# Gate and up products of a sparse experts layer as three split terms

## The chip, the cores and the metric

The kernel runs on one core of one Trainium2 chip. The metric is the device time of one execution in microseconds. Before the change three runs took 2247.78, 2249.47 and 2263.73 us; the median is 2249.47.

## The reference

A decoder of four layers works on x of shape (4, 512, 128) in float32; each layer is self attention, cross attention and a feed-forward part. What matters here is the feed-forward part of the first layer: a router chooses two of eight experts for each of the 2048 tokens, and each expert is a gated unit with 512 hidden features.

```python
x = x + _L0_ffn_ref(_layernorm(x, axis=-1), L0_ffn_router_w, L0_ffn_gate_w, L0_ffn_up_w, L0_ffn_down_w)
# for a token x and each of its two experts e:
#   y_e = (silu(x @ gate_w[e].T) * (x @ up_w[e].T)) @ down_w[e].T      gate_w, up_w: (8, 512, 128), down_w: (8, 128, 512)
# the two y_e are added with the router's weights
```

## The kernel before, in words

The program is a row of blocks, each with its own instruction list for every engine; a barrier stands between blocks. The order of the work inside a block is written out by hand, and semaphores say who waits for whom. There is no scheduler.

The layer is one block (`sparse_block`, with kind "silu"). A second block of the same code, with kind "relu" and 256 hidden features, serves the third layer.

**The head.** VectorE ends the layer norm, TensorE turns the normed rows, ScalarE copies them out (L3352), and TensorE makes the router's logits (L3373). VectorE then runs one chain of dependent operations: softmax with one exponential on ScalarE (L2509), the two best experts of each token (L2461 to L2468), the place of each pair of token and expert in a list sorted by expert (`vector_slots`, L3144 to L3183), with two short products and 32 small ones on TensorE in between. GpSimd waits for the index (L3173).

**The loop.** The sorted list is worked off in 39 slots of 128 rows, each slot with one expert. GpSimd gathers a slot's rows by an indirect DMA (L3264) and scatters a slot's results, eight slots later in its list (L3270). TensorE does for slot s, in this order: turn the rows of s + 2 (`turn_rows`, L3381), gate and up of s + 1 (`hidden_part`, L3404 and L3405, fp32, 128x128 by 128x512, weights at a register's address), down of s − 1 (`down`, L3424, four products of 128x128) and turn the hidden rows of s (`turn_hidden`, L3413, four transposes). ScalarE copies out the turned rows (`take_rows`, L3326), applies tanh to the gate (L3341) and copies out the turned hidden rows (L3348). VectorE makes the hidden rows in two operations (L3284, L3289) and copies out the result (`take_result`, L3296). Turned rows go through one PSUM bank, results through another, so `turn_rows` waits until the rows ahead are taken, and `down` until the result ahead is taken.

Weights of all experts lie in SBUF in one buffer, `w_ffn`: for each expert gate and up (1024 columns), then down (512 columns).

In the trace an fp32 product is two records of TensorE.

Of the kernel before, what the change touches and what calls it, by code (L numbers as in the profile page):

```python
# [30 lines left out]
F32 = mybir.dt.float32  # L31
F32R = mybir.dt.float32r
BF16 = mybir.dt.bfloat16
# [3020 lines left out]
class Sparse:  # L3054
# [3 lines left out]
    def __init__(self, net, sb, kind, wide):  # L3058
        n = B * QT
        self.kind = kind  # L3060
        self.router = Router(net, sb, kind != "silu")
        self.sums = sb("sums", [P, E8, PICKED], BF16)
        self.taken = sb("taken", [P, E8, PICKED], BF16)
        self.padded_i, self.padded = sb("padded_i", [P, E8], I32), sb("padded", [P, E8])
        self.end, self.base = sb("end", [P, E8]), sb("base", [P, E8])
        self.at = sb("at", [P, E8, PICKED])
        self.pos = sb("pos", [P, PICKED])
        self.pos_i = net.pos_i
        self.parts_i, self.parts = sb("parts_i", [P, 2, PICKED], I32), sb("parts", [P, 2, PICKED])
        self.lane = sb("lane", [P, PICKED, P], BF16)  # L3070
        self.slot = sb("slot", [P, PICKED, 2, SLOTS], BF16)
        self.index = sb("index", [P, SLOTS], I32)
        self.over = sb("over", [P, SLOTS, E8])
        self.expert = sb("expert", [P, SLOTS])
        self.wordsf, self.words = sb("wordsf", [P, SLOTS // PACKED]), sb("words", [P, SLOTS // PACKED], I32)
        self.rows, self.free = sb("rows_at", [P, SLOTS]), sb("free", [P, SLOTS])
        self.pair_at = sb("pair_at", [P, SLOTS], I32)
        self.xg = sb("xg", [P, XGS, P])
        self.xT = sb("xT", [P, XTS, P])
        self.t, self.a = sb("st", [P, 2, wide]), sb("sa", [P, 2, wide])  # L3080
        self.h, self.hT = sb("sh", [P, HS, wide]), sb("shT", [P, HS, wide])
        self.y = net.xnT_all[:, 0:YS * P].rearrange("p (s d) -> p s d", d=P)


# [116 lines left out]
def sparse_block(net, k, route, weight, table, hidden, fetch, constants):  # L3201
# [17 lines left out]
    bias_at = down_at + hidden  # L3219
    stride = bias_at + (hidden + P if bias else 0)  # L3220
    vector_route, scalar_route, tensor_route = route(net, r)
    rows_at = net.rows.rearrange("(t b p) d -> b p t d", b=B, p=P)
    stored = net.rows_stored + 16 * B

# [10 lines left out]
    with nc.Block() as block:  # L3235
# [18 lines left out]

        @block.gpsimd
        def _(pool):
            pool.wait_ge(net.rows_sem, stored)
            pool.wait_ge(sem("index_ready"), 1)
            for s in range(FULL_SLOTS + BEHIND):
                if s < FULL_SLOTS:  # L3260
                    if s >= XGS:

                        pool.wait_ge(sem("xT_done"), B + s - XGS + 1)
                    pool.indirect_dma_start(k.xg[:, s % XGS, :], None, net.rows, bass.IndirectOffsetOnAxis(k.index[:, s:s + 1], 0)).then_inc(net.gathered_sem[s % XGS], 16)  # L3264
                if s >= BEHIND and scattered:
                    o = s - BEHIND
                    if o == 0:
                        pool.wait_ge(sem("pairs_ready"), 1)
                    pool.wait_ge(sem("y_taken"), o + 1)
                    pool.indirect_dma_start(net.results, bass.IndirectOffsetOnAxis(k.pair_at[:, o:o + 1], 0), k.y[:, o % YS, :], None).then_inc(net.result_sem[o % YS], 16)  # L3270

        @block.vector
        def _(dve):
            ch = Chain(dve, sem("dve_chain"))

            def hidden_part(s):
                g, u = gate_banks[s % 2], up_banks[s % 2]
                dve.wait_ge(sem("act_done"), s + 1)
                if relu:
                    if s >= HS:  # L3280
                        dve.wait_ge(sem("h_turned"), s - HS + 1)
                    dve.tensor_tensor(k.h[:, s % HS], g[:, hidden:2 * hidden], k.t[:, s % 2], ALU.mult).then_inc(sem("h_ready"), 1)
                    return
                ch.link(dve.scalar_tensor_tensor(k.a[:, s % 2], k.t[:, s % 2], 1.0, g[:], ALU.add, ALU.mult))  # L3284
                dve.wait_ge(sem("up_done"), s + 1)
                if s >= HS:

                    dve.wait_ge(sem("h_turned"), s - HS + 1)
                dve.scalar_tensor_tensor(k.h[:, s % HS], u[:], 0.5, k.a[:, s % 2], ALU.mult, ALU.mult).then_inc(sem("h_ready"), 1)  # L3289

            def take_result(s):
                dve.wait_ge(sem("y_done"), s + 1)
                if s >= YS:

                    dve.wait_ge(kept_sem[s % YS], kept(s - YS))
                dve.tensor_copy(k.y[:, s % YS, :], y_bank[:, 0:P]).then_inc(sem("y_taken"), 1)  # L3296

            vector_layernorm(dve, ch, net.x, n.xn, n, sem("xn_ready"), early)
            for b in range(B):
                dve.wait_ge(sem("logits_done"), b + 1)  # L3300
                ch.link(dve.tensor_copy(net.logits[:, :, b, :], ps[b][:, 0:QT * E8].rearrange("p (t e) -> p t e", t=QT)))
            for _, _, loaded, count in constants:
                dve.wait_ge(loaded, count)
            vector_route(dve, ch, lambda: vector_slots(net, dve, ch, k, ps[6], ps[4], ps[5]))
            for s in range(FULL_SLOTS):
                if not bias:
                    hidden_part(s)
                if s >= 2:
                    take_result(s - 2)
                if relu and s == 4:  # L3310
                    ch.link(dve.tensor_tensor(net.x[:], net.x[:], n.xn[:], ALU.add))
            for s in range(FULL_SLOTS - 2, FULL_SLOTS):
                take_result(s)
            for b in range(fetch.near):
                fetch.add(dve, ch, b)
                for i in range(PIECES):
                    vector_norm_piece(dve, ch, net.x, n, b * QT, (b + 1) * QT, i)

        @block.scalar
        def _(act):  # L3320
            def take_rows(s):
                act.wait_ge(sem("xT_done"), B + s + 1)
                if s >= XTS:

                    act.wait_ge(sem("up_done" if silu else "gate_done"), s - XTS + 1)
                nc.scalar.copy(k.xT[:, s % XTS, :], xT_bank[:, 0:P]).then_inc(sem("xT_taken"), 1)  # L3326

            def activate(s):
                act.wait_ge(sem("gate_done"), s + 1)
# [20 lines left out]
            for b in range(B):  # L3350
                act.wait_ge(sem("xT_done"), b + 1)
                nc.scalar.copy(net.xnT_all[:, b * S:(b + 1) * S], x_banks[b][:]).then_inc(sem("xnT_ready"), 1)  # L3352
            scalar_route(act)
            take_rows(0)
            take_rows(1)
            activate(0)
# [8 lines left out]
        def _(pe):  # L3365
            words = [pe.alloc_register(f"words{i}_{net.names}") for i in range(SLOTS // PACKED)]
            own = pe.alloc_register(f"own_{net.names}")

            def scores(b):
                pe.wait_ge(sem("xnT_ready"), b + 1)  # L3370
# [12 lines left out]
            def expert_of(s):  # L3383

                word = words[s // PACKED]
                pe.reg_alu(own, word, E8 - 1, ALU.bitwise_and)
                pe.reg_alu(word, word, 3, ALU.logical_shift_right)
                pe.reg_mul(own, own, stride)
                return pe.snap(own, min_val=0, max_val=(E8 - 1) * stride)

            def hidden_part(s, at):
                pe.wait_ge(sem("xT_taken"), s + 1)
                if s >= 2:

                    pe.wait_ge(sem("h_ready"), s - 1)
                if bias:
                    out = gate_banks[s % 2][:, 0:hidden]
                    pe.matmul(out, w("ones")[0:1, :], weights[0:1, bass.ds(at + first + bias_at, hidden)], start=True, stop=False)
                    pe.matmul(out, k.xT[:, s % XTS, :], weights[:, bass.ds(at + first, hidden)], start=False, stop=True).then_inc(sem("gate_done"), 1)
                    return  # L3400
# [13 lines left out]
                last.then_inc(sem("h_turned"), 1)  # L3414

            def down(s, at):
                pe.wait_ge(sem("hT_taken"), s + 1)
# [661 lines left out]
```

## Time and profile before

| what | us |
|---|---|
| median of three runs | 2249.47 |
| the profiled execution, its own time | 2252.69 |
| its span | 2250.9 |
| TensorE busy, share of the span | 1826.4, 81% |
| VectorE | 1509.6, 67% |
| ScalarE | 1009.9, 45% |
| GpSimd | 614.5, 27% |
| the block's head, from the barrier to the first gather | 235.3 to 266.0 |
| its loop, from the first turned rows to the last result | 270.7 to 400.0 |

Busy shares are means over all blocks. Inside the block they differ: from 235 to 266 VectorE is busy for 23.3 of 31 us and GpSimd for none; from 283 to 390 TensorE is busy for 107.0 of 107. The table's other rows are read in the same way: a block's part is what its own limiting engine shows in its own stretch.

### The profile page before, as it was taken

How to read it: one execution, taken by the hardware profiler on the slowest of the kernel's cores; microseconds unless marked ns; L12 is line 12 of the kernel's file. 1: busy time of each engine (PE TensorE's matmuls, PEld its weight loads, DVE VectorE, ACT ScalarE, POOL GpSimd, SP SyncE). 2: the span in 40 equal slices, each digit the busy share in tenths (PEclk: the TensorE clock that was granted, in tenths of full speed). 3: DMA queues.
4: the chain of work that ended last, by engine and by line, in shares of the span. 5: the costliest groups of instructions: out<-in, count | busy, mean ns of one | idle time of the engine just before them, and what ended most of it. 6: DMA issues, size and time to landing. Idle time of an engine off the chain costs nothing. (4 is left out here: it accounts for less than half of the span.)

```text
span 2250.9 us, 33679 instructions
## 1 busy us (share of the span) xinstructions
PE 1826.4 (81%) x10588; PEld 1127.8 (50%) x10612; DVE 1509.6 (67%) x4116; ACT 1009.9 (45%) x2371; POOL 614.5 (27%) x953
## 2 busy tenths in 40 slices
PE   6699599489988976777776996574999789999898
PEld 3354366255554544333233554352433367877788
DVE  5667644767745757699988564526889665666655
ACT  3255144246644533455542443243577644444343
POOL 0242165121104310288863320344011010000110
PEclk8689699779966987799995997696799999999899
DMA  9321111331104200000005221133211100000000
GB/s 356 96 67 45 41 42 36 88 114 48 53 19 118 59 8 1 0 1 1 0 2 154 45 52 31 38 111 106 93 38 48 53 5 1 2 1 1 1 1 20
DMA packets 79518, 112.21 MB, mean 50 GB/s; under 512 B 14689, under 2 KB 49953, under 8 KB 78193
## 3 DMA queue, kind: packets, MB, share of 16 engines
q1 hardware_dynamic: 44000, 63.28, 8.5%
q0 software_dynamic: 34720, 46.23, 8.2%
q8 instruction: 90, 1.47, 0.3%
q14 instruction: 84, 0.68, 0.1%
q10 hardware_dynamic: 624, 0.54, 0.1%
HBM read 76.05 MB, written 38.49 MB: 51 GB/s over the span
## 5 line engine op out<-in xcount | busy, mean ns | idle before, releaser
L1088 DVE TENSOR_REDUCE m<-banks 128x1 f32<-128x512 f32 (+3 forms) x512 | 272.4, 583 | 74.2 <-PE banks L1252 47.8
L1528 DVE TENSOR_REDUCE m<-banks 128x2 f32<-128x308 f32 x384 | 166.5, 475 | 129.7 <-PE banks L1852 74.4
L1250 PE MATMUL banks<-K,Qf 32*128 32x512 f32 (+2 forms) x512 | 179.3, 498 | 13.6 <-PEq L372 8.5
L3825 PE MATMUL banks<-hc,w_start 128*128 128x512 f32 x256 | 126.7, 618 | 45.6 <-POOL hc L3761 45.6
L1296 PE MATMUL banks<-Q,K 32*128 32x512 f32 (+2 forms) x512 | 148.9, 483 | 15.2 <-ACT p L1220 7.9
L1796 ACT ACTIVATE p<-banks 128x512 f32<-128x512 f32 x240 | 132.5, 598 | 61.8 <-PE banks L1903 36.9
L3761 POOL TENSOR_TENSOR hc<-sh,cb 128x1024 f32<-128x1024 f32 x64 | 153.0, 2390 | 18.5 <-ACT cb L3784 9.4
L1220 ACT ACTIVATE p<-banks 128x512 f32<-128x512 f32 x256 | 136.9, 602 | 38.7 <-PE banks L1296 38.5
L3728 DVE TENSOR_TENSOR_SCAN sh<-banks,dbx 128x512 f32<-128x512 f32 x128 | 149.5, 1209 | 2.1
L458 PE MATMUL banks<-w_start,xn 128*128 128x128 f32 x192 | 44.2, 384 | 130.2 <-ACT xn L897 41.8
L2206 ACT ACTIVATE p<-banks,negm 128x154 f32<-128x154 f32 x256 | 95.9, 389 | 117.9 <-DVE negm L2099 117.9
L1852 PE MATMUL banks<-K,Qf 32*128 32x256 f32 x768 | 132.0, 358 | 14.3 <-DMA Qf<-stack_q_masked 7.2
L1296 PEld LDWEIGHTS banks<-Q,K 32*128 32x128 f32 x512 | 66.1, 194 | 136.0 <-ACT p L1220 56.4
L1220 ACT ACTIVATE w_ffn<-banks 128x512 f32<-128x512 f32 (+3 forms) x256 | 96.9, 443 | 52.9 <-PE banks L1298 52.5
L3264 POOL DMA_INDIRECT xg<-rows,index x78 | 76.0, 974 | 149.5 <-DVE index L3173 116.1
L1852 PEld LDWEIGHTS banks<-K,Qf 32*128 32x128 f32 x768 | 82.0, 205 | 55.1 <-DVE m L1528 30.8
L458 PEld LDWEIGHTS banks<-w_start,xn 128*128 128x128 f32 x192 | 32.2, 199 | 139.7 <-issue 60.4
L3825 PEld LDWEIGHTS banks<-hc,w_start 128*128 128x128 f32 x256 | 44.5, 191 | 107.1 <-POOL hc L3761 73.1
L2184 POOL COPY pr<-p 128x128 f32<-128x128 f32 x64 | 18.8, 293 | 283.7 <-ACT p L2206 283.7
L1250 PEld LDWEIGHTS banks<-K,Qf 32*128 32x128 f32 x512 | 78.9, 197 | 28.6 <-DVE m L1088 18.0
L3780 ACT ACTIVATE banks<-dt,A 128x512 f32<-128x512 f32 x128 | 84.2, 691 | 4.2 <-DVE sh L3728 4.1
L3424 PEld LDWEIGHTS banks<-w_ffn,shT 128*128 128x128 f32 x468 | 63.4, 191 | 41.1 <-issue 40.4
(487 smaller groups left out, 4543.3 us busy)
## 6 DMA issues: line engine op xcount, KB each, us to landing
Qf<-stack_q_plain POOLq DMA_DIRECT2D x48, 256.0 KB, 2.9
Qf<-stack_q_masked POOLq DMA_DIRECT2D x32, 256.0 KB, 3.0
K<-stack_k_self POOLq DMA_DIRECT2D x32, 256.0 KB, 3.1
w_ffn<-ffn_dram SPq DMA_DIRECT2D x1, 6144.0 KB, 37.0
stack_q_plain<-q_hi SPq DMA_DIRECT2D x24, 256.0 KB, 3.0
stack_q_masked<-q_hi SPq DMA_DIRECT2D x16, 256.0 KB, 2.9
stack_k_self<-k_hi SPq DMA_DIRECT2D x16, 256.0 KB, 3.7
K<-stack_k_ctx POOLq DMA_DIRECT2D x48, 80.0 KB, 2.7
```

Of the source, the lines that this page charges most:

```text
L1088: ins = dve.reduce_max(k.m[:, t, h:h + 1], bank[:, 0:(t + 1) * P if k.kind == "page" else S], AX)
L1220: nc.scalar.activation(k.p[:, x % PBUFS, q0:S], score_banks[x % 3][:, q0:S], ACT.Exp).then_inc(sem("exp_done"), 1)
L1250: last = pe.matmul(bank[:, 0:width], k.Qf[rows, n % k.nq, t * P:(t + 1) * P], k.K[rows, n % k.nks, 0:width], start=True, stop=True)
L1296: last = pe.matmul(bank[:, wide:S], k.K[rows, m % k.nks, kt * P:(kt + 1) * P], k.Q2[rows, m % 2, wide:S], start=True, stop=k.kind != "full")
L1528: dve.reduce_max(k.m[:, t:t + 2, h], first_banks[c % 3][:].rearrange("p (a k) -> p a k", a=2)[:, :, 0:S2], AX).then_inc(sem("max_done"), 1)
L1796: nc.scalar.activation(k.p[:, x % PBUFS, :], score_banks[x % 3][:], ACT.Exp).then_inc(sem("exp_done"), 1)
L1852: last = pe.matmul(bank[:, a * FULLRATE:(a + 1) * FULLRATE], k.Qf[rows, n % CQ, (t + a) * P:(t + a + 1) * P], k.K[rows, n % CK, :], start= ...
L2206: nc.scalar.activation(k.p[:, n % 2, j, 0:S2], ps[2 * (n % 2) + j % 2][:, j // 2 * S2:(j // 2 + 1) * S2], ACT.Exp, bias=k.negm[:, n % 2, j ...
L3728: dve.tensor_tensor_scan(k.h[:, u % 2, i], dA_banks[(2 * u + i) % 3][:], k.dbx[:, u % 2, i], 0.0, ALU.mult, ALU.add).then_inc(sem("h_ready ...
L3761: nc.gpsimd.tensor_tensor(k.hc[:, u % 2], k.h[:, u % 2], over(k.cb[:, u % 2], 1, 2), ALU.mult).then_inc(sem("hc_ready"), 1)
L3780: nc.scalar.activation(dA_banks[x % 3][:], k.dt[:, e], ACT.Exp, scale=k.A[:, i * NSTATE + s:i * NSTATE + s + 1]).then_inc(sem("dA_ready"), 1)
L3825: last = pe.matmul(y_banks[i][:], w("ident"), k.hc[:, u % 2, i], start=False, stop=(s == NSTATE - 1))
```

## The change

Only the block with kind "silu" computes in another way. Gate and up become three products each on float32r operands: high rows by high weights, high rows by low weights, low rows by high weights. "High" is the value rounded to float32r, "low" the rest.

- Weights: ScalarE writes the high part of gate and up of all experts into a new buffer `w_hi` (16 pieces of 128x512, `high_weights`), four pieces ahead of its exponential and twelve behind it. GpSimd subtracts the high part from the weights and writes the low part back in their place (16 pieces), ahead of its gathers. The first `hidden_part` waits for all 16.
- Rows: `take_rows` writes the high part `x_hi`; VectorE writes the low part `x_lo` (`low_rows`) from the PSUM bank, and frees the bank.
- The high weights' address is a second register.
- Buffers: `lane` shares its place with the two hidden buffers, now one buffer `sta`; the turned hidden rows lie in `xnT_all`. Both hold for the "relu" block too.

```diff
+        self.cut = kind == "silu"
+        if self.cut:
+            self.w_hi = sb("w_hi", [P, E8 * 2 * wide], F32R)
+            self.x_hi, self.x_lo = sb("x_hi", [P, XTS, P], F32R), sb("x_lo", [P, XTS, P], F32R)
...
+    pieces = E8 * kinds * hidden // S if k.cut else 0
+    beside = pieces // 4
...
         @block.gpsimd
         def _(pool):
+            for i in range(pieces):
+                high, own = piece_of(i)
+                pool.wait_ge(sem("w_high"), i + 1)
+                pool.tensor_tensor(weights[:, own].bitcast(F32R), weights[:, own], k.w_hi[:, high].bitcast(F32), ALU.subtract).then_inc(sem("w_ready"), 1)
             pool.wait_ge(net.rows_sem, stored)
             pool.wait_ge(sem("index_ready"), 1)
...
+            def low_rows(s):
+                dve.wait_ge(sem("x_high"), s + 1)
+                dve.tensor_tensor(k.x_lo[:, s % XTS, :], xT_bank[:, 0:P], k.x_hi[:, s % XTS, :].bitcast(F32), ALU.subtract).then_inc(sem("xT_taken"), 1)
...
             vector_route(dve, ch, lambda: vector_slots(net, dve, ch, k, ps[6], ps[4], ps[5]))
+            if k.cut:
+                low_rows(0)
+                low_rows(1)
             for s in range(FULL_SLOTS):
                 if not bias:
                     hidden_part(s)
+                if k.cut and s + 2 < FULL_SLOTS:
+                    low_rows(s + 2)
                 if s >= 2:
                     take_result(s - 2)
...
+                if k.cut:
+                    nc.scalar.copy(k.x_hi[:, s % XTS, :], xT_bank[:, 0:P]).then_inc(sem("x_high"), 1)
+                else:
+                    nc.scalar.copy(k.xT[:, s % XTS, :], xT_bank[:, 0:P]).then_inc(sem("xT_taken"), 1)
+
+            def high_weights(lo, hi):
+                for i in range(lo, hi):
+                    high, own = piece_of(i)
+                    nc.scalar.copy(k.w_hi[:, high], weights[:, own]).then_inc(sem("w_high"), 1)
...
+            high_weights(0, beside)
             scalar_route(act)
+            high_weights(beside, pieces)
             take_rows(0)
...
+            def product(out, s, at, cols, width, done):
+
+                w_hi = k.w_hi[:, bass.ds(at[1] + cols, width)]
+                w_lo = weights[:, bass.ds(at[0] + first + cols, width)].bitcast(F32R)
+                pe.matmul(out, k.x_hi[:, s % XTS, :], w_hi, start=True, stop=False)
+                pe.matmul(out, k.x_hi[:, s % XTS, :], w_lo, start=False, stop=False)
+                pe.matmul(out, k.x_lo[:, s % XTS, :], w_hi, start=False, stop=True).then_inc(sem(done), 1)
...
+                if k.cut:
+                    if s == 0:
+                        pe.wait_ge(sem("w_ready"), pieces)
...
+                        product(gate_banks[s % 2][:], s, at, 0, hidden, "gate_done")
+                        product(up_banks[s % 2][:], s, at, hidden, hidden, "up_done")
+                    return
```

The order of instructions changes in three places. On ScalarE, at the end of the head, from the copy of the turned normed rows to the first turned rows (the difference of both programs; `w_ffn_7` is the weights' buffer):

```order
+L3386 COPY xnT_all<-banks 128x512 x4
+L3360 CAST w_hi<-w_ffn_7 128x512 x4
 L2509 ACTIVATE t<-g 128x128
-L3326 COPY xT<-banks 128x128 x2
```

Four copies of weights now stand ahead of the exponential; the twelve others follow it. On GpSimd, at the start of its list in the block:

```order
+L3268 UNCONDITIONAL_BRANCH
+L3273 TENSOR_TENSOR w_ffn_7<-w_ffn_7,w_hi 128x512 x16
+L3281 DMA xg<-rows,index 128x128 x9
+L3287 DMA results<-xnT_all,pair_at 12288x128
```

The 16 subtractions stand ahead of the first gather. On VectorE, in the middle of the loop, one slot before the change (`sa` and `sh` are the two hidden operations, `xnT_all` takes the result):

```order
L3284 SCALAR_TENSOR_TENSOR sa<-st,banks 128x512
L3289 SCALAR_TENSOR_TENSOR sh<-banks,sa 128x512
L3296 COPY xnT_all<-banks 128x128
```

and one slot now:

```order
L3301 SCALAR_TENSOR_TENSOR sta<-sta,banks 128x512
L3306 SCALAR_TENSOR_TENSOR sh<-banks,sta 128x512
L3310 TENSOR_TENSOR x_lo<-banks,x_hi 128x128
L3317 COPY xnT_all<-banks 128x128
```

The low part of the rows of s + 2 stands between the hidden rows of s and the result of s − 2.

## Rows read from the trace of the kernel before

**Rows 1.** The page's first line: the profiled execution's span and its instructions.

```profile
span 2250.9 us, 33679 instructions
```

**Rows 2.** Stretches: length, busy time by engine, then TensorE's granted clock, DMA share, GB/s.

```profile
266.00:275.00 9.00, 5.04 (x8) 2.25 (x9) 4.36 (x20) 1.13 (x3) 6.83 (x8) 0.50 0.16 45
283.00:390.00 107.00, 107.00 (x578) 74.61 (x577) 53.57 (x102) 45.81 (x102) 62.75 (x65) 1.00 0.15 40
```

**Rows 3.** Timeline of two slots: start us, us, engine, line, operation [idle before <-releaser].

```profile
332.22 0.27 PE L3381 MATMUL banks<-w_start,xg 128*128 128x128 f32 x1
332.33 1.02 PE L3404 MATMUL banks<-w_ffn,xT 128*128 x2
332.90 0.27 ACT L3326 COPY xT<-banks 128x128 f32<-128x128 f32 x1
333.19 1.02 PE L3405 MATMUL banks<-w_ffn,xT 128*128 x2
334.04 0.97 POOL L3264 DMA_INDIRECT xg<-rows,index  x1 [0.30 <-issue]
334.74 0.69 DVE L3289 SCALAR_TENSOR_TENSOR sh<-banks,sa 128x512 f32<-128x512 f32 x1
334.94 0.60 PE L3413 MATMUL banks<-w_start,sh 128*128 128x128 f32 x4
335.35 0.28 DVE L3296 COPY xnT_all<-banks 128x128 f32<-128x128 f32 x1
335.38 0.27 PE L3381 MATMUL banks<-w_start,xg 128*128 128x128 f32 x1
```

**Rows 4.** Timeline of TensorE in the last stage: three-term products and fp32 products.

```profile
2151.02 0.48 PE L3004 MATMUL banks<-x_hi,w_hi 128*128 128x512 f32 x1
2151.80 1.05 PE L3016 MATMUL banks<-w_ffn,eh 128*128 128x128 f32 x8
2152.61 0.48 PE L3004 MATMUL banks<-x_hi,w_hi 128*128 128x512 f32 x1
```

**Rows 5.** Timeline of the stage's head, on ScalarE, VectorE and GpSimd.

```profile
241.93 0.58 ACT L3352 COPY xnT_all<-banks 128x512 f32<-128x512 f32 x1 [1.87 <-PE banks L458]
245.76 0.29 DVE L2484 TENSOR_TENSOR g<-logits,rm 128x128 f32<-128x128 f32 x1
246.09 0.31 ACT L2509 ACTIVATE t<-g 128x128 f32<-128x128 f32 x1 [3.57 <-DVE g L2484]
246.43 0.29 DVE L2486 TENSOR_REDUCE sum<-t 128x16 f32<-128x128 f32 x1 [0.38 <-ACT t L2509]
266.04 1.05 POOL L3264 DMA_INDIRECT xg<-rows,index  x1 [46.83 <-DVE index L3173]
```

**Rows 6.** Timeline of vector operations alone, then beside GpSimd's subtractions; a ScalarE cast.

```profile
406.46 2.31 DVE L3130 SCALAR_TENSOR_TENSOR x<-w_ffn,scale,x 128x128 f32<-128x128 f32 x8 [6.46 <-DMA w_ffn<-results]
...
432.91 4.21 DVE L3130 SCALAR_TENSOR_TENSOR x<-w_ffn,scale,x 128x128 f32<-128x128 f32 x8
433.86 1.32 POOL L867 TENSOR_TENSOR q_lo<-w_ffn,q_hi 128x512 fp32r<-128x512 f32 x1 [9.79 <-ACT q_hi L923]
435.15 1.30 POOL L867 TENSOR_TENSOR k_lo<-w_ffn,k_hi 128x512 fp32r<-128x512 f32 x1
443.51 0.62 ACT L923 CAST q_hi<-w_ffn 128x512 fp32r<-128x512 f32 x1
```

**Rows 7.** Timeline of another stage's head: GpSimd and VectorE on one another.

```profile
819.91 0.74 POOL L2675 TENSOR_TENSOR w_lo<-w_ffn,w_hi 128x256 fp32r<-128x256 f32 x1
819.97 0.71 DVE L390 TENSOR_SCALAR bits<-var 128x4 int32<-128x4 int32 x1
```

**Rows 8.** Timeline of the stage's last slots: TensorE starts behind ScalarE.

```profile
395.44 0.58 ACT L3348 COPY shT<-banks 128x512 f32<-128x512 f32 x1 [1.59 <-PE banks L3413]
396.17 1.15 PE L3424 MATMUL banks<-w_ffn,shT 128*128 x8 [0.76 <-ACT shT L3348]
397.16 0.60 PE L3413 MATMUL banks<-w_start,sh 128*128 128x128 f32 x4
```

More of the change, by code:

```diff
@@ L3069, in __init__ @@
         self.parts_i, self.parts = sb("parts_i", [P, 2, PICKED], I32), sb("parts", [P, 2, PICKED])
-        self.lane = sb("lane", [P, PICKED, P], BF16)
         self.slot = sb("slot", [P, PICKED, 2, SLOTS], BF16)
@@ L3079, in __init__ @@
         self.xT = sb("xT", [P, XTS, P])
-        self.t, self.a = sb("st", [P, 2, wide]), sb("sa", [P, 2, wide])
-        self.h, self.hT = sb("sh", [P, HS, wide]), sb("shT", [P, HS, wide])
+        both = sb("sta", [P, max(4 * wide, PICKED * P // 2)])
+        self.lane = both[:, 0:PICKED * P // 2].bitcast(BF16).rearrange("p (j l) -> p j l", l=P)
+        self.t, self.a = (both[:, 2 * wide * i:2 * wide * (i + 1)].rearrange("p (n h) -> p n h", n=2) for i in range(2))
+        self.h = sb("sh", [P, HS, wide])
+        self.hT = net.xnT_all[:, YS * P:YS * P + HS * wide].rearrange("p (n h) -> p n h", n=HS)
         self.y = net.xnT_all[:, 0:YS * P].rearrange("p (s d) -> p s d", d=P)
@@ L3221, in sparse_block, with piece_of @@
     vector_route, scalar_route, tensor_route = route(net, r)
+    pieces = E8 * kinds * hidden // S if k.cut else 0
+    beside = pieces // 4
+    def piece_of(i):
+        e, at = divmod(i * S, kinds * hidden)
+        return slice(i * S, (i + 1) * S), slice(first + e * stride + at, first + e * stride + at + S)
     rows_at = net.rows.rearrange("(t b p) d -> b p t d", b=B, p=P)
@@ L3325, in take_rows @@
                     act.wait_ge(sem("up_done" if silu else "gate_done"), s - XTS + 1)
-                nc.scalar.copy(k.xT[:, s % XTS, :], xT_bank[:, 0:P]).then_inc(sem("xT_taken"), 1)
+                if k.cut:
[6 more added lines that the diff above has]
+                    nc.scalar.copy(k.w_hi[:, high], weights[:, own]).then_inc(sem("w_high"), 1)
             def activate(s):
@@ L3367, in _ @@
             own = pe.alloc_register(f"own_{net.names}")
+            high = pe.alloc_register(f"high_{net.names}")
             def scores(b):
@@ L3387, in expert_of @@
                 pe.reg_alu(word, word, 3, ALU.logical_shift_right)
+                if k.cut:
+                    pe.reg_mul(high, own, kinds * hidden)
                 pe.reg_mul(own, own, stride)
-                return pe.snap(own, min_val=0, max_val=(E8 - 1) * stride)
+                at = pe.snap(own, min_val=0, max_val=(E8 - 1) * stride)
+                return at, pe.snap(high, min_val=0, max_val=(E8 - 1) * kinds * hidden) if k.cut else None
+            def product(out, s, at, cols, width, done):
[4 more added lines that the diff above has]
+                pe.matmul(out, k.x_lo[:, s % XTS, :], w_hi, start=False, stop=True).then_inc(sem(done), 1)
             def hidden_part(s, at):
@@ L3395, in hidden_part @@
                     pe.wait_ge(sem("h_ready"), s - 1)
+                if k.cut:
+                    if s == 0:
+                        pe.wait_ge(sem("w_ready"), pieces)
+                    if relu:
+                        product(gate_banks[s % 2][:], s, at, 0, 2 * hidden, "gate_done")
+                    else:
+                        product(gate_banks[s % 2][:], s, at, 0, hidden, "gate_done")
+                        product(up_banks[s % 2][:], s, at, hidden, hidden, "up_done")
+                    return
+                at = at[0]
                 if bias:
@@ L3416, in down @@
             def down(s, at):
+                at = at[0]
                 pe.wait_ge(sem("hT_taken"), s + 1)
```

## The prediction

> **What bounds the kernel now.** I read the page first, to find the stage, then the timeline of the stage's head and of two slots of its loop, then other stages for the price of what is new. The kernel is a row of stages with a barrier between them, so what the stage gains or loses is what the kernel gains or loses. The chain of waits reaches back only into the last stage and says nothing here.
>
> The stage has two halves with different limits. In the loop TensorE is busy without a gap, at full clock [rows 2]. One slot takes 335.38 − 332.22 = 3.16 us [rows 3]: 0.11 to turn rows, 0.86 for gate (332.33 to 333.19), 0.86 for up, so that the down product begins at 334.05, 0.89 for down and 0.44 for turning hidden. The other engines wait. ScalarE copies the turned rows from 0.68 to 0.95 after the slot's first transpose. A GpSimd transfer takes 0.97 plus 0.30 of issue, so two per slot take 2.54.
>
> The head is one dependent chain on VectorE, from the logits through top-2 to the list of indices. GpSimd does nothing until the index is there at about 266 [rows 5]. ScalarE is free from 242.5 but for the exponential at 246.09.
>
> **The change, part by part.** *The products.* Each of 78 fp32 products becomes three float32r passes. The last stage has that form: from one group of three to the next takes 2152.61 − 2151.02 = 1.59, and in it stands the same eight-record fp32 block as our down product, 0.89 long [rows 3, 4]. That leaves 1.59 − 0.89 = 0.70 for three passes with their loads, against 0.86. Register-set addresses are no new cost: the down products have one each, 0.89 for four. So TensorE's own work in a slot becomes 0.11 + 2 × 0.70 + 0.89 + 0.44 = 2.84, 0.32 less.
>
> *The new wait in the loop.* VectorE now computes the low part of the rows (`low_rows`), and the program puts that ahead of `take_result`. Before, the result copy followed the hidden part directly. Now it stands behind a wait for ScalarE's high part of rows that TensorE has turned at the start of this same slot. And the down product waits for that result copy. Measured from the slot's first transpose: the ScalarE copy ends at 0.95 [rows 3]; 0.03 from a ScalarE end to the vector operation behind it (246.40 to 246.43) [rows 5]; `low_rows` takes 0.28, as the copy of that shape does [rows 3], and ends at 1.26. The result copy can begin 0.08 before its predecessor ends (335.35 against 335.43) [rows 3] and ends at 1.46. TensorE's down product starts 0.15 after its releaser (396.02 to 396.17) [rows 8], so at 1.61. Its products would let it start at 0.11 + 1.40 = 1.51. A down product that starts after a wait also takes 0.99 to the next instruction, not 0.89 [rows 8]. So the slot becomes 1.61 + 0.99 + 0.44 = **3.04**, 0.12 less. Over the 37 slots between the ends that is **−4.4**. Bounds: with no wait 2.84, 37 × 0.32 = −11.8. With `low_rows` and the restart each 0.1 longer, 3.24, +3.0. I take 3.04, since each link has a row. VectorE itself (two operations of 0.69, two of 0.28) and GpSimd's 2.54 stay below it.
>
> *The head.* ScalarE's 16 copies (0.62 each) [rows 6] cost nothing: four fit in the 3.5 us ahead of the exponential (4 × 0.62 = 2.5), twelve behind it (7.4) end at about 254, and ScalarE's next work is the first rows, after 266. If that cover were short, the exponential would start late and the whole chain with it. GpSimd's 16 subtractions of 128x512 take 1.3 each; the first can start when ScalarE's first copy is done, at 242.5 + 0.6, so they run from about 243.2 to about 264. By themselves they too end before the index is wanted. But they stand beside VectorE's chain, and **rows show that the two engines hold each other up**. Eight vector operations with two SBUF inputs take 2.31 alone. With two GpSimd subtractions of exactly this shape beside them they take 4.21 [rows 6]: 1.90 lost, 0.95 a piece. It holds for one-input operations too: in another stage a TENSOR_SCALAR on 4 columns, started 0.06 after a subtraction of 0.74, takes 0.71 and ends with it [rows 7].
>
> In the head nearly every vector operation has two SBUF inputs, or is a one-input operation from SBUF to SBUF. The first that meets the subtractions starts at 245.76 [rows 5]. Two pieces have then passed, 14 remain: 14 × 0.95 = 13.3. Some of the chain runs free beside a piece: the exponential's trip and two operations behind it (1.2), four reductions (1.2), two operations on PSUM, one reduction and the wait for TensorE's counts (1.4), together 3.8. So the head grows by 13.3 − 3.8 = **+9.5**. Below: if short operations and casts slip in between pieces, half of it, +5. Above: if each piece stops VectorE for its whole 1.27, 14 × 1.27 − 3.8 = +14.0. I take 0.95 because that row has the same piece and nearly the same vector operations. The lane comparisons at the end of the chain come after the last piece and keep their time.
>
> The Trainium skill, "SBUF — State Buffer", section "Who interferes with whom", states an exclusive lock: a vector operation with two SBUF inputs, or in a two-port mode, and a GpSimd operation that reads SBUF block each other for the whole instruction. By that rule the head would cost the +14.0, and the sum below +9.1 instead of +4.6. The rows agree in kind, but show 0.95 of a piece's 1.3 lost.
>
> *The first slots.* The clock is at half here (0.50) [rows 2]: a product of 0.86 takes 1.72, one of 0.70 1.40, and some four products run so: −1.3. Against it, `low_rows(0)` stands behind the end of the routing on VectorE, and the second transpose and the first product behind it: about +0.7. I take −0.5, between −1.3 and +0.5.
>
> Merged buffers and the turned hidden rows' new place move no instruction and cost nothing. The other expert stage keeps its instructions.
>
> **The sum.** +9.5 − 4.4 − 0.5 = +4.6. Against the profiled execution's 2252.69 (a span of 2250.9 [rows 1] and 1.8 around it) that is 2257.3. That execution stands 3.2 above the median 2249.47, so a median run should come to **2254**.
>
> **Rivals.**
> 1. *The wait in the loop does not bind* (result copies are early enough): 2.84 a slot, +9.5 − 11.8 − 0.5 = −2.8, so 2246.7. For it: only about 0.1 us separates the down product's two starts. Against: three links would each have to be shorter than their rows. Chance 0.16.
> 2. *The subtractions hide*, as GpSimd's idle time suggests: 0 − 4.4 − 0.5, so 2244.6; with rival 1 as well, 2237. For it: GpSimd is idle and done by 264. Against: [rows 6] and [rows 7]. Chance 0.15.
> 3. *Each piece stops VectorE for its whole length*: +14.0 − 4.4 − 0.5 = +9.1, so 2258.6. For it: the operation in [rows 7] ended with the piece. Against: the 0.95. Chance 0.14. It is what the Trainium skill's section above states.
> 4. *TensorE's clock falls in the loop.* At present no gap stands between its products there, at 1.00; in the head, where it mostly waits, it has 0.50 [rows 2]. The change puts a gap of about 0.1 us into each slot. If that kept the clock at 0.50, TensorE's 2.84 would become 5.7 and 37 slots 37 × 2.5 = 94 longer, so 2343. It decides if the granted clock of the loop leaves 1.00. Against: a gap of 0.1 in 3.0 is little. Chance 0.05.
>
> That the products don't get shorter at all is excluded by [rows 4], which are the same three terms with the same shapes.
>
> **How the numbers follow.** The forecast, lock and wait both as measured, has 0.50 and gives 2254. Its own range is head +7 to +12 and loop 0 to −7, 2249 to 2261. To hold 8 in 10 the range takes in rivals 1, 3 and most of 2, and leaves out rival 4 and rivals 1 and 2 together: 2242 to 2265. One per cent is 22.5 us, about what a measurement of this kernel can tell from no change: 2227 and 2272. Faster by more needs both rivals 1 and 2 and yet more: 0.03. Slower by more needs rival 4, or the upper ends of head and loop with another stall: 0.06. Within it: 0.91.
>
> **What would show it.** Vector operations of top-2 stretched from 0.29 to about 1 us while GpSimd subtracts, and the first gather near 275.5 instead of 266.04. A slot of about 3.04 with TensorE idle ahead of the down product, released by VectorE's result copy. Three float32r passes in 0.70. ScalarE's exponential still at 246.1. I am wrong if vector operations keep their lengths beside the subtractions, if slots take 2.84, or if the loop's clock is below 1.00.

## The result and the profile after

Nineteen runs of the changed kernel have a median of 2263.91 us (2260.74 to 2271.44), nineteen of the kernel before taken among them 2255.33. The two medians are 8.6 apart; the ratio, estimated from all the runs, is 1.0044 with an interval of 1.0028 to 1.0061: **about 10 us slower** (6.3 to 13.8). The forecast had the sign and the place, with 4.6 us; the loss is about twice that. Of the 10 us between the forecast 2254 and 2263.91, 5.9 are the starting point: three runs of the kernel before had a median of 2249.47, the nineteen have 2255.33. The profiled execution took 2266.58.

The first lines of the page after, which answer to [rows 1]:

```profile
span 2264.6 us, 33985 instructions
## 1 busy us (share of the span) xinstructions
PE 1830.5 (81%) x10666; PEld 1144.1 (51%) x10690; DVE 1529.8 (68%) x4155; ACT 1018.9 (45%) x2387; POOL 635.5 (28%) x969
```

GpSimd's busy time has grown by 21 us, its sixteen subtractions, and VectorE's by 20, the 39 new subtractions of the rows (0.29 each) and the stretched operations below among them. Shares over the span don't say what that costs. The head's timeline does (start, length, engine, line, operation, [idle before <-releaser]); it answers to [rows 5]:

```profile
242.02 2.18 ACT L3360 CAST w_hi<-w_ffn 128x512 fp32r<-128x512 f32 x4
242.72 20.59 POOL L3273 TENSOR_TENSOR w_ffn<-w_ffn,w_hi 128x512 fp32r<-128x512 f32 x16 [23.90 <-ACT w_hi L3360]
245.36 1.22 DVE L2484 TENSOR_TENSOR g<-logits,rm 128x128 f32<-128x128 f32 x1
246.62 0.31 ACT L2509 ACTIVATE t<-g 128x128 f32<-128x128 f32 x1 [2.43 <-DVE g L2484]
249.18 1.24 DVE L2463 TENSOR_TENSOR picks<-picks,w_constf 128x128 f32<-128x128 f32 x1
250.45 0.29 DVE L2464 TENSOR_REDUCE rm<-picks 128x16 f32<-128x128 f32 x1
260.11 0.17 DVE L3153 TENSOR_SCALAR padded_i<-banks 128x8 int32<-128x8 f32 x1 [0.29 <-PE banks L3196]
260.94 1.19 DVE L3155 CAST padded<-padded_i 128x8 f32<-128x8 int32 x1
276.26 1.04 POOL L3281 DMA_INDIRECT xg<-rows,index  x1 [12.95 <-DVE index L3179]
```

While GpSimd subtracts (242.72 to 263.31), operations of VectorE with two tensors in SBUF, two casts and a TENSOR_SCALAR stretch, most of them from 0.17 or 0.29 to 0.9 to 1.2. A reduction of 128x128 keeps its 0.29, and an operation that reads a PSUM bank its 0.17. Against the same operations of the kernel before, thirteen are longer, by 0.43 to 1.02 each and **10.65 together**. A stretched operation of 128x128 or 128x8 ends with the piece that it met: L2463 runs from 249.18 to 250.42 and its piece from 248.95 to 250.26, the cast L3155 from 260.94 to 262.13 and its piece from 260.84 to 262.10. One operation with two tensors (L2488) came just as a piece ended and kept its 0.29. Sixteen casts on ScalarE take nothing from the chain: the exponential follows its input at once and is only late with it.

A slot of the loop, up to the start of the next, which answers to [rows 3]:

```profile
322.82 0.27 PE L3418 MATMUL banks<-w_start,xg 128*128 128x128 f32 x1
322.85 0.47 PE L3435 MATMUL banks<-w_hi,x_hi 128*128 x1
323.50 0.27 ACT L3353 CAST x_hi<-banks 128x128 fp32r<-128x128 f32 x1
323.62 0.40 PE L3435 MATMUL banks<-w_hi,x_hi 128*128 x1
323.81 0.29 DVE L3310 TENSOR_TENSOR x_lo<-banks,x_hi 128x128 fp32r<-128x128 f32 x1 [1.08 <-ACT x_hi L3353]
324.01 0.28 DVE L3317 COPY xnT_all<-banks 128x128 f32<-128x128 f32 x1
324.54 1.15 PE L3483 MATMUL banks<-w_ffn,xnT_all 128*128 x8
325.53 0.60 PE L3471 MATMUL banks<-w_start,sh 128*128 128x128 f32 x4
325.97 0.27 PE L3418 MATMUL banks<-w_start,xg 128*128 128x128 f32 x1
```

A slot is 325.97 − 322.82 = **3.15**, as long as before. The two groups of three passes are shorter, as forecast (0.77 from 322.85 to 323.62, then 0.69): the last pass starts at 324.08, so its successor could start at 324.31. But the result copy ends at 324.29, and the down products start only at 324.54: 0.23 of TensorE's time are gone there, and 0.10 more in the time from the down products to the transposes, 0.99 where it was 0.89. Over 28 slots in the middle a slot takes 3.156 before and 3.159 after.

The stretch that answers to [rows 2] shows the granted clock at 0.98, nearly all of it at the upper of its two levels (2.4 GHz), with TensorE busy 104.66 of 107:

```profile
283.00:390.00 107.00, 104.66 (x631) 84.51 (x631) 62.68 (x133) 45.69 (x102) 63.24 (x65) 0.98 0.16 42
```

Each kernel's block can be cut at three marks: VectorE's first statistics, GpSimd's first gather, and the first memset of the block behind it. The two columns "again" are second executions, see below.

| us | before | again | after | again |
|---|---|---|---|---|
| head, to the first gather | 30.72 | 30.70 | 41.34 | 41.18 |
| first gather to the next block | 155.96 | 156.29 | 154.93 | 155.46 |
| the block | 186.68 | 186.99 | 196.27 | 196.64 |

So the head costs 10.55, the rest gives back 0.9, and the block's +9.6 is close to the 9.9 that the runs show. The spans of the two pairs of profiles lie 13.7 and 7.3 apart; what differs behind the block is told with the repeats.

### The profile page after: what moved, and what is told of

Same layout as the page of the kernel before. It is cut to its first block and busy times, and to the rows that moved or that the text cites. A ratio compares the mean times of both kernels' runs of the same rounds, so it can differ in the third digit from the quotient of the medians.

```text
span 2264.6 us, 33985 instructions
## 1 busy us (share of the span) xinstructions
PE 1830.5 (81%) x10666; PEld 1144.1 (51%) x10690; DVE 1529.8 (68%) x4155; ACT 1018.9 (45%) x2387; POOL 635.5 (28%) x969
## 3 DMA queue, kind: packets, MB, share of 16 engines
q8 instruction: 91, 1.49, 0.3%
## 5 line engine op out<-in xcount | busy, mean ns | idle before, releaser
L707 POOL DMA_DIRECT2D Qf<-stack_q_plain x32 | 17.2, 536 | 241.7 <-PE banks L1278 241.2
```

## The experiments

The theory behind them: the head is late because VectorE and GpSimd keep each other out of SBUF, and the loop gains nothing because the down products wait for a result copy that the new subtraction of the rows delays. The rivals: ScalarE's sixteen casts make the head late; the loop is bound by something else. Lengths of slots are means over 28 of them.

**1. Result first.** VectorE takes the result ahead of the low rows.

```diff
-                if k.cut and s + 2 < FULL_SLOTS:
-                    low_rows(s + 2)
                 if s >= 2:
                     take_result(s - 2)
+                if k.cut and s + 2 < FULL_SLOTS:
+                    low_rows(s + 2)
```

> One change to the changed kernel: in VectorE's loop the copy of the result two slots back stands ahead of the subtraction that makes the low part of the rows two slots on. Theory (TensorE's down products wait for that copy, and start 0.25 us behind it): the copy then ends before ScalarE's copy of the turned tiles, the down products start 1.51 us after the row's start of the hidden product instead of 1.72, the stop between down and transposes is 0.89 instead of 0.99, and a slot takes 1.51 + 0.89 + 0.44 = 2.84 us instead of 3.15: 37 slots x 0.31 = 11.5 us less than the changed kernel, about 1.5 us less than the kernel before. The head stays as it is (first gather at about 276). Rival (the slot is set by something else, such as the three products on TensorE or the chain rows, high part, low part, products): the slot stays at 3.15, and the time within 1 us of the changed kernel's, some 10 us above the kernel before.

Measured: the head 41.34, as in the changed kernel; the slot **2.820**; from first gather to the next block 143.20, 11.7 less than the changed kernel's 154.93. A slot in the timeline:

```profile
324.95 0.27 PE L3418 MATMUL banks<-w_start,xg 128*128 128x128 f32 x1
325.10 0.28 DVE L3317 COPY xnT_all<-banks 128x128 f32<-128x128 f32 x1
326.44 1.05 PE L3483 MATMUL banks<-w_ffn,xnT_all 128*128 x8
327.33 0.60 PE L3471 MATMUL banks<-w_start,sh 128*128 128x128 f32 x4
327.77 0.27 PE L3418 MATMUL banks<-w_start,xg 128*128 128x128 f32 x1
```

The copy now ends a microsecond ahead of need; the down products start 1.49 behind the turned rows, and 0.89 and 0.44 follow. The rival falls: that order kept the three terms' gain from the loop. The runs don't show the gain: 2259.68 (12 runs), ratio 1.0020 (0.9995 to 1.0045), so 1 below to 10 above the kernel before, where the block (184.54) is 2.1 below; on this see the two repeats at the end.

**2. One subtraction of sixteen.** Fifteen low parts are left out; the sixteen casts stay.

```diff
-            for i in range(pieces):
+            for i in range(min(pieces, 1)):
...
-                        pe.wait_ge(sem("w_ready"), pieces)
+                        pe.wait_ge(sem("w_ready"), 1)
+                        pe.wait_ge(sem("w_high"), pieces)
```

> GpSimd makes the first of its 16 subtractions alone; the other fifteen low parts are left out (their place holds the full weights), and TensorE waits for the sixteenth high part instead. Everything else, ScalarE's sixteen copies among it, is as in the changed kernel. Theory (VectorE's small operations of the router stand still while a subtraction holds the memory): the router's operations are back at 0.29 us, the first gather is back at about 266.5 (0.6 us for the one subtraction left), and the time is 9.5 to 10 us below the changed kernel's, within 1 us of the kernel before; the loop keeps its slot of 3.15. Rival (the head is late because ScalarE's copies stand in front of the exponentials, or because of what the sixteen copies themselves take): the first gather stays at 275 or later and the time is within 2 us of the changed kernel's.

```profile
242.93 1.27 POOL L3273 TENSOR_TENSOR w_ffn<-w_ffn,w_hi 128x512 fp32r<-128x512 f32 x1 [23.91 <-ACT w_hi L3360]
247.81 0.29 DVE L2463 TENSOR_TENSOR picks<-picks,w_constf 128x128 f32<-128x128 f32 x1
265.83 1.04 POOL L3281 DMA_INDIRECT xg<-rows,index  x1 [21.63 <-DVE index L3179]
```

The head's timeline shows the router back at 0.29 and the head at 30.71, where the kernel before has 30.72. So ScalarE's sixteen casts cost nothing. The block is 185.72, 1.0 below the kernel before. The runs gave 2262.61, ratio 1.0014 (0.9986 to 1.0041). That interval holds the block's difference, but the median is not the expected 9.5 below the changed kernel's; on this too see the repeats.

**3. Both edits.**

> Both edits together: one subtraction in place of sixteen (fifteen low parts are left out), and the copy of the result ahead of the subtraction of the next rows. Theory: the two costs lie in different stretches, so they add: 21 us less than the changed kernel, 11 to 12 us less than the kernel before (ratio about 0.995). Rival (the two overlap, or the shorter loop brings the gathers or the stores into the path): less than 15 us below the changed kernel.

Measured: head 30.70, slot 2.820, the block 173.79, 22.5 less than the changed kernel's 196.27 and 12.9 less than before. The two costs are separate and add. Runs: 2247.92, ratio 0.9968 (0.9943 to 0.9993), 7 us (2 to 13) below the kernel before, where 11 to 12 were expected.

**4. Memsets for subtractions.**

```diff
-            for i in range(pieces):
+            for i in range(min(pieces, 1)):
...
+            if k.cut:
+                for i in range(20):
+                    if i >= 1:
+                        pool.wait_ge(sem("filled"), i)
+                    pool.memset(k.h[:], 0.0).then_inc(sem("filled"), 1)
...
```

> As with one subtraction (fifteen low parts are left out), but GpSimd then writes a tile of 128x1024 twenty times over, 0.95 us each, through the same stretch of the router, work that reads nothing. Theory A (only an operation of GpSimd that reads two tiles of the memory keeps VectorE's two-operand operations waiting; the Trainium skill's page SBUF - State Buffer, section Who interferes with whom, has it so): VectorE's reductions and two-operand operations stay at 0.29 us and the first gather is at about 267; only casts and one-operand operations may be longer. Theory B (whatever GpSimd does in the memory stops VectorE): the small operations are 0.7 to 1.2 us and the first gather is at 274 or later, up to 8 us behind the run with one subtraction.

```profile
244.06 20.36 POOL L3278 MEMSET sh<- 128x1024 f32 x20
248.70 0.29 DVE L2468 SCALAR_TENSOR_TENSOR t<-picks,g 128x128 f32<-128x128 f32 x1
252.41 0.71 DVE L3154 TENSOR_SCALAR padded_i<-padded_i 128x8 int32<-128x8 int32 x1
253.16 0.97 DVE L3155 CAST padded<-padded_i 128x8 f32<-128x8 int32 x1
254.17 0.17 DVE L3156 TENSOR_TENSOR_SCAN end<-w_start,padded 128x8 f32<-128x8 f32 x1
270.80 1.04 POOL L3286 DMA_INDIRECT xg<-rows,index  x1 [6.39 <-DVE index L3179]
```

Neither theory has all of it. As A has it, every operation with two tensors in SBUF keeps its length, also the scan that took 1.19 beside a subtraction. But casts and TENSOR_SCALARs on SBUF stretch, to 0.55 to 0.97, and there are more of them than I had counted: the head is 35.77, 5 longer. So there are two kinds of hindrance: what reads keeps out VectorE's second operand, and what only writes still keeps out casts and TENSOR_SCALARs. The Trainium skill, "SBUF — State Buffer", section "Who interferes with whom", draws the first line between a GpSimd instruction that reads SBUF and one that only writes it, and lets copies, casts and tensor_scalar contend with GpSimd too. These rows agree with both (0.29 and 0.17 kept; 0.71 and 0.97 stretched). Whether one tile read would do as much as two, no run here shows.

**5. The router's tiles in PSUM**, all subtractions as in the changed kernel.

```diff
...
+    if k.cut:
+        bank = ps[7][:, 0:S].rearrange("p (a n e) -> p a n e", a=4, e=E8)
+        r.t, r.picks = bank[:, 1], bank[:, 2:4]
+        r.sel = [r.picks[:, i] for i in range(2)]
```

> The changed kernel with two tiles of the router, the scores of the second round (t) and the picks, in a free bank of PSUM in place of SBUF (and one more copy far behind, since two operands can't both lie there). The subtractions stay. Theory (a subtraction of GpSimd keeps out a VectorE operation that reads its two tensors from SBUF; one that takes an operand from PSUM goes on): the seven operations of top-2 with such an operand are at 0.3 us while GpSimd subtracts, where the changed kernel has 0.9 to 1.2, and the cast of the picks at about 0.4 in place of 1.33; those with two SBUF operands stay long, and as the subtractions still run to about 263, later operations (down to the ones that make the slots) now stand still in their place: the first gather 2 to 4 us earlier than in the changed kernel, at 272 to 274. Rival (any tensor operation of VectorE is kept out while GpSimd reads two tiles): the same lengths as in the changed kernel, the first gather at 276.

```profile
240.12 20.13 POOL L3278 TENSOR_TENSOR w_ffn<-w_ffn,w_hi 128x512 fp32r<-128x512 f32 x16 [23.59 <-ACT w_hi L3365]
245.59 0.91 DVE L2462 TENSOR_TENSOR banks<-g,top 128x128 f32<-128x128 f32 x1
246.53 0.30 DVE L2463 TENSOR_TENSOR banks<-banks,w_constf 128x128 f32<-128x128 f32 x1
249.50 0.42 DVE L3151 CAST taken<-banks 128x256 bf16<-128x256 f32 x1
251.77 1.19 DVE L3156 CAST padded<-padded_i 128x8 f32<-128x8 int32 x1
254.21 1.18 DVE L3158 TENSOR_TENSOR base<-end,padded 128x8 f32<-128x8 f32 x1
```

With one operand in PSUM the same operation (L2463) takes 0.30 in place of 1.24, in the middle of the same subtractions; those with two in SBUF (L2462, L3158) still wait. The head is 38.13 in place of 41.3, since the sixteen pieces now meet later operations (the last row's took 0.17 in the changed kernel). Both halves of the theory hold, and the rival, the same lengths and a head of 41.3, falls.

**6. The result copied twice**, in the order of the changed kernel, to see whether the copy's end sets the start of the down products.

```diff
...
+                if k.cut:
+                    dve.tensor_copy(k.waste[:], y_bank[:, 0:P])
                 dve.tensor_copy(k.y[:, s % YS, :], y_bank[:, 0:P]).then_inc(sem("y_taken"), 1)
```

> The changed kernel, with VectorE copying the result twice, one copy right behind the other, the second releasing TensorE. Theory (the end of VectorE's copy sets the start of the down products): they start 0.25 us behind the second copy, which ends 0.20 later than the one copy did, so the slot grows from 3.15 to 3.35. Rival (the stop of 0.25 is TensorE's own and the copy is early enough): the slot stays at 3.15.

```profile
324.88 0.28 DVE L3320 COPY xnT_all<-banks 128x128 f32<-128x128 f32 x1
325.40 1.15 PE L3486 MATMUL banks<-w_ffn,xnT_all 128*128 x8 [0.25 <-DVE xnT_all L3320]
```

The slot is 3.359: 0.20 more, and the start 325.40 lies 0.24 behind the second copy's end at 325.16. The copy sets the start.

**7. ScalarE's copy late**: result first, and the turned hidden rows copied three times, so that ScalarE lets TensorE go.

```diff
...
+                for i in range(2 if k.cut else 0):
+                    nc.scalar.copy(k.hT[:, s % HS], hT_banks[s % 2][:, 0:hidden]).then_inc(sem("copied"), 1)
+                    act.wait_ge(sem("copied"), 2 * s + i + 1)
```

> The result copied ahead of the subtraction, as in the first experiment, and ScalarE's copy of the turned hidden rows made three times over, one behind the other, the third releasing TensorE's down products: now these wait for ScalarE and no longer for VectorE. What is asked is how long TensorE takes from that copy's end to its down products. Theory (how long TensorE takes to start again depends on who lets it go): 0.15 us behind ScalarE, as in [rows 8]. Rival (it takes 0.25 in every slot of this loop, whoever lets it go, and the 0.15 of [rows 8], read behind the last slot, doesn't hold inside): 0.25. By either the slot is some 3.6 to 3.9 us (three copies of 0.59 and the waits between them, then 0.99 and 0.44).

```profile
323.41 0.58 ACT L3385 COPY xnT_all<-banks 128x512 f32<-128x512 f32 x1
324.13 1.15 PE L3486 MATMUL banks<-w_ffn,xnT_all 128*128 x8 [0.51 <-ACT xnT_all L3385]
```

The copy ends at 323.99 and the same products of the same loop start 0.14 behind it; one slot earlier it is 0.15. Behind VectorE it was 0.24 in the sixth experiment and 0.25 in the changed kernel. So the place in the loop is not what makes the 0.25. The result fits the theory, but the edit exchanges two things at once: the engine, and the wait at which TensorE stands. Two starts of the same transposes behind one and the same wait (for `xT_taken`) tell them apart. In the kernel before ScalarE releases it, in the changed kernel VectorE:

```profile
271.22 0.27 ACT L3326 COPY xT<-banks 128x128 f32<-128x128 f32 x1 [24.82 <-PE banks L3381]
271.63 0.45 PE L3381 MATMUL banks<-w_start,xg 128*128 128x128 f32 x1 [0.45 <-ACT xT L3326]
```

```profile
282.24 0.29 DVE L3310 TENSOR_TENSOR x_lo<-banks,x_hi 128x128 fp32r<-128x128 f32 x1
282.67 0.45 PE L3418 MATMUL banks<-w_start,xg 128*128 128x128 f32 x1 [1.27 <-DVE x_lo L3310]
```

It is 0.14 in both, so VectorE as the releaser doesn't cost the 0.1 more, and the theory falls. What differs is where the wait stands in TensorE's own list. In the changed kernel's slot the wait for VectorE's copy (`y_taken`) is an instruction of its own; the register instruction comes behind it, and then the weight load at 324.54 (records of TensorE's sequencer, PEldq: durations in ns, first and last start in us):

```profile
L3479 PEldq EVENT_SEMAPHORE  x1: 51/51/51, 324.3 to 324.3; - x1
L3483 PEldq FUSED_REGOPS  x1: 46/46/46, 324.4 to 324.4; - x1
```

In this experiment that wait (L3482 here) was over at 322.8, and only the register instruction, at 324.0, stood between ScalarE's copy and the products. One instruction more in between goes with 0.1 us more. No run exchanges the two waits, so this is read from the list and not tested by a change.

**8. The split made a block ahead.** GpSimd makes high and low parts between the cross-attention block's head groups; the high parts go to HBM and come back; result first.

```diff
+                for i in split_of(n):
+                    high, own = split_at(i)
...
+                    pool.tensor_copy(high.bitcast(F32R), net.w0[:, own]).then_inc(sem("w_high"), 1)
+                    pool.wait_ge(sem("w_high"), i + 1)
+                    pool.tensor_tensor(net.w0[:, own].bitcast(F32R), net.w0[:, own], high, ALU.subtract).then_inc(sem("w_split"), 1)
...
+                    sp.dma_start(net.high_dram[:, i * S:(i + 1) * S], split_at(i)[0]).then_inc(net.high_out[i % RINGS], 16)
...
+                for i in range(4):
+                    sp.dma_start(k.w_hi[:, i * 2048:(i + 1) * 2048].bitcast(F32), net.high_dram[:, i * 2048:(i + 1) * 2048]).then_inc(net.high_in, 16)
```

> All sixteen high and low parts are still made, but not in the head: GpSimd makes them (a cast and a subtraction each) in the cross-attention block ahead, in its idle time of some 4 us per group of heads, through three pieces of a tile that is free there; SP stores the high parts to HBM, and the experts block loads them back in four transfers of 1 MB behind the stores of the rows. The copy of the result stands ahead of the subtraction of the next rows. ScalarE and GpSimd do nothing for the weights in the head. Theory (the head's cost is the place of the subtractions alone, the loop's the order of VectorE's two operations): the first gather is back at about 31 us behind the block's start (30.7 in the kernel before, 41.3 in the changed one), the slot is 2.82, and from the block's start to the memset that opens the next block it is some 13 us less than in the kernel before; the attention block ahead grows by 0 to 4 us, as its VectorE stands still behind a subtraction at times; 8 to 13 us less than the kernel before, 17 to 23 less than the changed one. Rival (the load of 4 MB is late for the first product, or the attention block pays for the subtractions as the head did): the time is within 4 us of the kernel before.

Timeline of GpSimd, then the line of the DMA view for the load (KB each, median us to landing):

```profile
141.02 0.61 POOL L1723 CAST xnT_all<-w_ffn 128x512 fp32r<-128x512 f32 x1
141.72 1.28 POOL L1725 TENSOR_TENSOR w_ffn<-w_ffn,xnT_all 128x512 fp32r<-128x512 f32 x1
263.50 1.05 POOL L3317 DMA_INDIRECT xg<-rows,index  x1 [40.91 <-DVE index L3214]
...
w_hi<-high_weights SPq DMA_DIRECT2D x4, 1024.0 KB, 8.1
```

Head 30.60, slot 2.827, the block 174.50: 12.2 to 12.5 less than before, with nothing left out. The block ahead ended at 232.9, within the 230 to 235 of the other profiles. Twelve runs gave **2246.07** against 2256.63, ratio 0.9961 (0.9942 to 0.9981): about 9 us (4 to 13) faster than the kernel before, and its slowest run (2256.02) is below the fastest run of the changed kernel in the comparison at the top (2260.74). The edit holds both remedies, and the head and the slot show each at its own place.

**9 and 10. Both kernels again**, for a second profile each.

> The kernel before once more, for a second profile: what the block behind the experts (from its first memset, 251 us in the one run with a late result copy moved, 242 in the kernel before) takes from one execution to the next. If the granted clock there is a matter of the execution: another length than 242 us and another pattern of clock than in the first profile, while the experts block itself repeats within 0.5 us. If it belongs to the kernel: 242 us again, with the clock at 1.00 some 24 to 36 us behind the block's start.

> The changed kernel once more, for a second profile, as the run before it. From its block's start to the first gather 41.3 us and to the next block's memset 196 us again, within 0.5; the block behind it 247 us again if its clock belongs to the kernel, some other length up to 254 if to the execution.

The experts block repeats (the table above, within 0.4 for the whole block). The block behind it does not: 242.39 and 246.29 us in the kernel before, 246.81 and 249.35 in the changed one. One stretch of 12 us, beginning 24 us behind that block's first memset, in three executions: the kernel before, its repeat, the first experiment (the last columns are the granted clock, DMA share and GB/s):

```profile
446.00:458.00 12.00, 9.18 (x34) 4.71 (x34) 7.66 (x12) 5.47 (x12) 5.32 (x6) 1.00 0.44 134
```

```profile
445.88:457.88 12.00, 9.74 (x20) 4.95 (x21) 4.46 (x7) 4.61 (x10) 1.36 (x2) 0.58 0.42 131
```

```profile
443.19:455.19 12.00, 11.10 (x22) 4.93 (x21) 4.86 (x7) 3.73 (x8) 1.62 (x2) 0.50 0.42 132
```

The same kernel had the clock at 1.00 (2.4 GHz) there once and at 0.58 once, most of the stretch at the lower level of 1.2 GHz, without any change in that block; in the 24 us ahead TensorE had been busy for 21.41 and 21.50. So part of what follows the experts block is a matter of the execution. In the first two experiments that block took 251.06 and 252.39, longer than in any profile of the two kernels, which is where their block's gain went in those executions. An earlier end of the experts block doesn't bring this on by itself: the third and the eighth experiment end it earlier still (408.51 and 407.40, where the first has 419.19) and have 246.66 and 246.76 behind it, while the fourth ends it later (426.57) and has 253.46. Nor is it the chance of one profile in the first experiment, whose runs' interval (1 below to 10 above) leaves out the block's −2.1. What makes the block behind longer stays open. What the experiments say of the mechanism rests on the experts block alone.

## Why the prediction was right and wrong, step by step

- **The head, forecast +9.5: +10.55.** Kind and place were right. The price of 0.95 a piece, taken from [rows 6], holds for six of the thirteen operations (0.93 to 0.95); four lost 0.62 to 0.64, since a reduction had run free in their piece, one 0.43 and two 1.02. Together that is 10.65, all of the head's loss. In the forecast's own terms 13.3 − 10.65 = 2.65 ran free beside the pieces, and not 3.8. The Trainium skill, "SBUF — State Buffer", section "Who interferes with whom", lets the one that issued first block the other for its whole instruction. The trace agrees, since the stretched operations of 128x128 and 128x8 end 0.03 to 0.16 behind the end of their piece. The prediction read 0.95 of 1.3 as less than that rule, and rival 3 made +14.0 of it; but a stretched operation starts 0.1 us or more into its piece, and its own work lies at the piece's end, so the same rule costs 1.02 at most here. Rival 2 (the subtractions hide) fell with the second experiment, rival 3's sum with these lengths. I had the exponential still at 246.1; it came at 246.62, since the operation ahead of it was the first to be stretched.
- **The loop, forecast −4.4: −0.6. This is the step that failed,** a term of right mechanism and wrong size. The chain was as told up to the end of the result copy: 1.46 behind the turned rows by the forecast, 324.29 − 322.82 = 1.47 measured. From there I let TensorE start 0.15 later, at 1.61, by [rows 8]. It started at 1.72: the restart took 0.25. [rows 8] shows the restart behind another wait, the one for ScalarE's copy, with one instruction less between it and the products. The seventh experiment shows 0.14 to 0.15 behind that wait in this very loop, the sixth 0.24 behind VectorE's. That 0.1 made the slot 1.72 + 0.99 + 0.44 = 3.15 in place of 3.04, and so nothing was left of 0.12 a slot. Over 37 slots it is the missing 4 us. The prediction's upper bound (3.24) had a restart 0.1 longer in it; its likeliest value had not. The −0.6 comes from the slots near both ends, none of it from the 28 in the middle.
- **The first slots, forecast −0.5:** from first gather to the fourth turned rows it takes 12.52 and 12.82 us in the two profiles of the kernel before, 12.16 and 12.47 after, so about −0.36.
- **The sum** by measured terms is +10.55 − 0.6 − 0.36 = +9.6; the runs have +9.9. The range held the time, but the likeliest value was half of what came: the head's loss was 1.05 larger and the loop's gain 3.8 smaller than forecast, and both errors point the same way.
- **Rival 1** (the wait doesn't bind, 2.84) is what the loop does once the order is changed: 2.82. As forecast it was wrong, the wait binds. **Rival 4** (the clock falls in the loop) was wrong: 0.98 with a stop of 0.23 in each slot. (Its row with 0.50 is of the first slots, 266 to 275, not of the head.)
- Three float32r passes in 0.70 (two groups and the turn of the rows in 1.49, forecast 1.51), and registers' addresses at no cost, held.

## What to carry to other kernels

A shorter product gives nothing in a loop where a copy ends just as the products do: look in each engine's list for what stands ahead of the copy that another engine waits for, and put that copy first (here 0.33 us a slot for two lines exchanged). An idle GpSimd is not a free place for tensor work beside a chain of small VectorE operations on SBUF; put it in another stretch, as the eighth experiment does, or give the chain an operand in PSUM, as the fifth does. And a restart taken from a row must be one behind the same wait: count what stands in the waiting engine's list between that wait and the work.

## What the runs showed of the hardware

- TensorE's restart at the down products: 0.14 to 0.15 us behind the wait for ScalarE's copy, the last ahead of the products in its list, 0.24 to 0.25 behind the wait for VectorE's, one instruction earlier. At the transposes, behind one and the same wait, it is 0.14 for either engine.
- A subtraction of 128x512 on GpSimd costs a waiting VectorE operation at most 1.02 of its 1.27 us, for the operation ends with the piece; none waited for two pieces. The sixteen pieces took 20.59 with thirteen such operations among them, 1.29 a piece.
- Writing alone also hinders: beside memsets a cast of 128x8 took 0.97 in place of 0.17, while two-tensor operations of 128x128 kept 0.29.
- An operand in PSUM instead of SBUF brings the same operation from 1.24 to 0.30 beside the subtractions.
